# Layer 0's PSUM banks dealt out anew, and the rounding of the dense input moved from ScalarE to GpSimd

## The edit

In layer 0 the scores of a batch are issued together into banks 0 to 3, after both maxima of the batch before have been taken. The transposed scores alternate between banks 4 and 5 where they had 2 and 3; the turned maxima share bank 4 with them, and the turned normalised output shares bank 5. The product with the values, its turned form and the projected output share bank 6, and the pieces go through bank 7. New waits go with the shared banks, the residual lags by one step more, the loop has one step more, and the order within a step differs on TensorE, ScalarE and VectorE. The layer-1 loop keeps its order. In the dense stage ScalarE rounds the core's own first chunk only, GpSimd multiplies by the inverse scale, rounds and clips the other seven, and both begin after the inverse scale is there.

```diff
@@ -249,7 +249,10 @@
             stats_step = {}
             for b in range(nb if first else 0):
                 stats_step.setdefault(b - 12 if b < CB else b - 11 if b < 2 * CB else b - 8 if b < 3 * CB else b - LEAD, []).append(b)
-            LAST = nb + TL + 3
+            LAST = nb + TL + 4 if first else nb + TL + 3
+            NORM_BANK, MAX_BANK, T_BANK, OUT_BANK = (5, 4, 4, 6) if first else (7, 6, 2, 4)
+            OUT_LAG = 3 if first else 2
+            PROJECTED = bank[6][:, 3 * P:4 * P] if first else bank[7][:, S:S + D]
             X_BY_ACT, X_BY_SP = (-9, -7), (2, 6, 10, 14)
             FFN_LOAD_STEPS = (17, 18, 20, 21, 22, 24, 25, 26)
@@ -263,13 +266,13 @@
                 if not first and (b, half) == (nb - 1, 1):
                     return 4
-                return 2 * half if b < TL else 0
+                return 2 * half
             def piece_bank(c, p):
                 if first and (c, p) == (1, V_PIECE):
-                    return bank[6]
-                return bank[(0, 1, 6, 5)[p]] if first and c == 0 else bank[5]
+                    return bank[4]
+                return bank[(0, 1, 2, 5)[p]] if first and c == 0 else bank[7]
             def q_slot(c):
                 return c % 2
...
@@ -557,6 +560,23 @@
                                 ins = nc.tensor.matmul(out[:, :], WQ[:, weights, :], XNT[:, u, :], start=True, stop=True)
                             ins.then_inc(piece_mm, 1)
+                        def all_scores(b):
+                            c = b // CB
+                            u, tok = q_slot(c), slice(b % CB * S, (b % CB + 1) * S)
+                            wait(pe, maxed, 2 * b)
+                            if b == 0:
+                                pe.wait_ge(low, low_order[0, Q_PIECE] + 1)
+                            if b % CB == 0:
+                                pe.wait_ge(kept, order[c, Q_PIECE] + 1)
+                                spread_done(pe, c)
+                            for g in range(NG):
+                                rows = slice(R * g, R * (g + 1))
+                                ins = nc.tensor.matmul(bank[g], HL[rows, u, q_hi, tok], KD[rows, u, :, tok],
+                                                       start=True, stop=True, tile_position=(rows.start, 0))
+                                if g % 2:
+                                    ins.then_inc(s_mm, 1)
                         def scores(b, half):
                             c = b // CB
...
@@ -588,28 +604,39 @@
                             u, tok = q_slot(c), slice(b % CB * S, (b % CB + 1) * S)
                             if g == 0 and b == 0:
-                                pe.wait_ge(maxed, 2 * TL if first else 2 * (nb - 1))
+                                if first:
+                                    pe.wait_ge(kept, order[1, V_PIECE] + 1)
+                                    pe.wait_ge(biases_made, 1)
+                                else:
+                                    pe.wait_ge(maxed, 2 * (nb - 1))
                             wait(pe, exped, b * NG + g - 1)
+                            if first and g == 0:
+                                wait(pe, m_kept, min(b + TL - 1, nb))
+                            if first and g == 1:
+                                wait(pe, of_kept, b - 2)
                             if not first:
-                                nc.tensor.matmul(bank[2 + g % 2], identb, maskT, start=True, stop=False)
+                                nc.tensor.matmul(bank[T_BANK + g % 2], identb, maskT, start=True, stop=False)
                             if g == 0:
                                 if b % CB == 0:
                                     pe.wait_ge(prob_in[u], 16 * NPROB * (c // 2 + 1))
                                 pe.wait_ge(m_in[b % 2], 16 * (b // 2 + 1))
-                            nc.tensor.matmul(bank[2 + g % 2], KP[u][0:MROW + 1, g, tok], QD[u][0:MROW + 1, g, :, tok],
+                            nc.tensor.matmul(bank[T_BANK + g % 2], KP[u][0:MROW + 1, g, tok], QD[u][0:MROW + 1, g, :, tok],
                                              start=first, stop=True).then_inc(st_mm, 1)
                         def turn_maxima(b):
                             pe.wait_ge(maxed, 2 * b + 2)
                             wait(pe, m_kept, b)
-                            wait(pe, normed, b - TL)
+                            if first:
+                                wait(pe, exped, (b + 1 - TL) * NG + 3)
+                            else:
+                                wait(pe, normed, b - TL)
                             if first and b == 0:
                                 pe.wait_ge(kept, order[1, V_PIECE] + 1)
                             if first and b == 0:
                                 pe.wait_ge(clips_in, 16 * len(clip_loads))
-                            nc.tensor.matmul(bank[6][0:H, 0:S], M[:, b % 2, :], identb, start=True,
+                            nc.tensor.matmul(bank[MAX_BANK][0:H, 0:S], M[:, b % 2, :], identb, start=True,
                                              stop=True).then_inc(m_turned, 1)
                         def product_v(b):
@@ -617,6 +644,9 @@
                             if b == 0:
                                 pe.wait_ge(otz, 1)
                             wait(pe, ot_kept, b)
+                            if first:
+                                wait(pe, normed, b)
+                                wait(pe, added, b - 2)
                             for half in range(2):
                                 pe.wait_ge(exped, b * NG + 2 * half + 2)
                                 for j in range(2):
...
@@ -633,7 +663,8 @@
                         def turn_out(b):
                             pe.wait_ge(ot_kept, b + 1)
-                            wait(pe, m_kept, min(b + TL + 1, nb))
+                            if not first:
+                                wait(pe, m_kept, min(b + TL + 1, nb))
                             wait(pe, normed, b)
@@ -643,14 +674,18 @@
                         def turn_normed(b):
                             pe.wait_ge(normed, b + 1)
-                            wait(pe, added, b)
-                            if first and b == 0:
-                                pe.wait_ge(biases_made, 1)
-                            nc.tensor.transpose(bank[7][:, 0:S], OQ[:, b % 2, :], identf).then_inc(of_turned, 1)
+                            if first:
+                                pe.wait_ge(exped, min((b + 3) * NG, nb * NG))
+                            else:
+                                wait(pe, added, b)
+                            nc.tensor.transpose(bank[NORM_BANK][:, 0:S], OQ[:, b % 2, :], identf).then_inc(of_turned, 1)
                         def project_out(b):
                             pe.wait_ge(of_kept, b + 1)
-                            nc.tensor.matmul(bank[7][:, S:S + D], OF[:, b % 2, :], WO[:, L, :],
+                            if first:
+                                pe.wait_ge(normed, min(b + 2, nb))
+                                wait(pe, added, b)
+                            nc.tensor.matmul(PROJECTED, OF[:, b % 2, :], WO[:, L, :],
                                              start=True, stop=True).then_inc(proj, 1)
                         def turn_biases():
...
+                        for s in range(START, LAST if first else START):
+                            t_, o = s - TL, s - TL - 1
+                            if alive(s):
+                                all_scores(s)
+                            if s == 0:
+                                pe.wait_ge(otz, 1)
+                            if s == 1:
+                                turn_biases()
+                            elif 0 <= s < TL:
+                                warm(WARM_FILL, bank[6][:, 3 * P:4 * P])
+                            if alive(t_):
+                                scores_T(t_, 0)
+                                scores_T(t_, 1)
+                            if s == LAST - 2:
+                                warm(WARM_END[3])
+                            if alive(o - 2):
+                                project_out(o - 2)
+                            if alive(o):
+                                product_v(o)
+                            if alive(t_):
+                                scores_T(t_, 2)
+                            if 0 < s < TL:
+                                warm(WARM_FILL, bank[6][:, 3 * P:4 * P])
+                                turn_maxima(s - 1)
+                            if alive(t_):
+                                scores_T(t_, 3)
+                            for c, p in at_step.get(s, []):
+                                piece(c, p)
+                            if s in (-8, -7):
+                                warm(WARM_PIECE)
+                            if s == LAST - 4:
+                                pe.wait_ge(kept, len(PIECES))
+                                pe.wait_ge(low, len(LOWS))
+                                warm(WARM_END[1])
```

(130 more changed lines are left out.)

11 lines of the change are left out of this document (4 added, 7 removed).

## What the kernel has to compute

```python
# x: (32, 128, 128) f32, ctx: the same. Per batch: 16 heads of 8.
x = x + attention(layernorm(x), ctx, ctx)          # layer 0, softmax(q k^T / sqrt(8)) v, then Wo
x = x + quantised_ffn(layernorm(x))                # layer 0, dense, inner 352
x = x + causal_attention(layernorm(x), ctx, ctx)   # layer 1
x = x + moe(layernorm(x))                          # layer 1: 16 experts, top 4, and a shared one

def act_fake_quant(x, clip):                       # one scale for the whole tensor
    scale = sigmoid(clip) * max(abs(x)) / 127
    return clip_to(round(x / scale), -128, 127) * scale

def quantised_ffn(x):
    xq = act_fake_quant(x, clip_x)
    h = act_fake_quant(silu(xq @ wq_gate.T) * (xq @ wq_up.T), clip_down)
    return h @ wq_down.T
```

## Baseline

| what | before |
|---|---|
| median, 3 runs | 293.58 us |
| profiled execution: time, span of the slowest core | 295.55, 293.7 us |
| spans of the 8 cores | 288.4 to 293.7 us |
| PE, DVE, ACT, POOL busy share | 91%, 77%, 65%, 53% |
| scores for the maxima, 144 MATMUL, mean of one | 388 ns |
| maxima, 72 TENSOR_REDUCE, mean of one | 1217 ns |
| exponentials, 144 ACTIVATE, mean of one | 601 ns |
| maxima turned for two batches in succession, start | 105.11, 109.44 us |

### One profiled run, no edit

How to read it: one execution, slowest core, us unless ns; L and a number is a source line. 1 busy time by engine, 2 the same in 40 slices (tenths; PEclk the granted TensorE clock), 3 DMA queues, 4 the chain that set the end, 5 groups by cost and what they waited for, 6 DMA issues and landing times. The chain is left out here.

```text
span 293.7 us, 6897 instructions; the slowest of 8 cores (288.4 to 293.7 us)
## 1 busy us (share of the span) xinstructions
PE 267.2 (91%) x2430; PEld 160.0 (54%) x2430; DVE 225.8 (77%) x467; ACT 192.2 (65%) x404; POOL 155.7 (53%) x213
## 2 busy tenths in 40 slices
PE   8889799799999999999998987668899898999995
PEld 8654455546656565665654684225783356644442
DVE  4588689859999999989898774999659415778663
ACT  6237687757878787787877549997213573556653
POOL 8169808128869797897881513655037001207771
PEclk9999999979999999999999999999999999999999
DMA  6775665827385564556410000000003000000000
GB/s 125 193 189 134 173 165 146 146 83 189 93 226 152 147 168 124 173 160 181 113 56 4 2 0 2 1 0 0 3 0 108 2 2 2 3 0 1 0 2 36
DMA packets 26004, 24.27 MB, mean 83 GB/s; under 512 B 4145, under 2 KB 23794, under 8 KB 25970
## 3 DMA queue, kind: packets, MB, share of 16 engines
q1 hardware_dynamic: 21072, 18.91, 24.0%
q0 software_dynamic: 1008, 3.34, 5.1%
q10 hardware_dynamic: 3890, 1.57, 2.3%
HBM read 16.33 MB, written 7.34 MB: 81 GB/s over the span
## 5 line engine op out<-in xcount | busy, mean ns | idle before, releaser
L909 DVE TENSOR_REDUCE M<-PS 128x8 bf16<-128x1024 f32 x72 | 87.3, 1217 | 9.7 <-PE PS L581 9.3
L784 ACT ACTIVATE PT<-PS 128x512 f32<-128x512 f32 x144 | 82.4, 601 | 14.2 <-PE PS L600 13.7
L600 PE MATMUL PS<-QDW,KPB 97*128 97x512 f16 x144 | 54.5, 387 | 3.9 <-DMA QDW<-MT 3.3
L1081 PE MATMUL PS<-onesf 128*128 128x128 f32 x286 | 40.7, 290 | 1.4 <-DVE onesf L1069 1.1
L627 PE MATMUL PS<-PT,VR 128*25 128x128 f32 x1152 | 39.3, 276 | 0.0
L1081 PEld LDWEIGHTS PS<-onesf 128*128 128x128 f32 x286 | 37.0, 203 | 3.6 <-issue 2.3
L581 PE MATMUL PS<-KD,HL 32*128 32x512 f16 x144 | 28.1, 388 | 3.7 <-DVE M L909 2.5
L627 PEld LDWEIGHTS PS<-PT,VR 128*25 128x25 f32 x1152 | 29.6, 104 | 2.2 <-issue 1.7
L600 PEld LDWEIGHTS PS<-QDW,KPB 97*128 97x128 f16 x144 | 13.4, 97 | 26.4 <-issue 18.6
L1534 POOL TENSOR_TENSOR HLE<-HE,HH 128x512 f16<-128x512 f32 x15 | 17.3, 1157 | 19.2 <-ACT HH L1650 19.0
L438 POOL TENSOR_SCALAR NWT<-STATS 128x4 f32<-128x4 f32 x14 | 2.7, 195 | 42.7 <-DVE KD L888 26.4
(11 more groups left out here) (223 smaller groups left out, 578.0 us busy)
## 6 DMA issues: line engine op xcount, KB each, us to landing
k_scratch<-HL SPq DMA_DIRECT2D x27, 128.0 KB, 3.7
q_scratch<-HL SPq DMA_DIRECT2D x27, 128.0 KB, 3.8
KPB<-k_scratch SPq DMA_DIRECT2D x9, 384.0 KB
QDW<-q_scratch SPq DMA_DIRECT2D x36, 96.0 KB
CX<-in_ctxT SPq DMA_DIRECT2D x9, 256.0 KB, 3.7
X<-in_x SPq DMA_DIRECT2D x6, 256.0 KB, 4.7
w_raw<-in_w POOLq DMA_DIRECT2D x6, 256.0 KB, 4.6
w_raw<-in_w POOLq DMA_DIRECT2D x3, 320.0 KB, 3.8
```

The costliest lines, as they stand in the source:

```text
L600: nc.tensor.matmul(bank[2 + g % 2], KP[u][0:MROW + 1, g, tok], QD[u][0:MROW + 1, g, :, tok], start=first, stop=True).then_inc(st_mm, 1)
L784: nc.scalar.activation(PT[:, b % 2, g, :], bank[2 + g % 2], ACT.Exp, scale=SCALE).then_inc(exped, 1)
L909: nc.vector.tensor_reduce(M[:, b % 2, 2 * HG * half:2 * HG * (half + 1)], PS[:, at:at + 1024].rearrange("p (h t) -> p h t", t=S), AX.X, AL ...
L1081: nc.tensor.matmul(at, onesf[:, :], onesf[:, :], start=True, stop=True)
```

## Measured

The edit cost 4.5% of the run time.

| | before | after |
|---|---|---|
| median | 294.5 us (293.57 to 295.59, 4 runs) | 308.91 us (305.69 to 323.53, 4 runs) |
| profiled execution, time | 295.55 us | 309.69 us |
| spans of the 8 cores | 288.4 to 293.7 us | 301.5 to 307.9 us |
| DVE, ACT busy on the page's core | 225.8, 192.2 us | 225.1, 187.0 us |

The ratio is 1.045, with a 95% interval of 1.035 to 1.056: the kernel became slower. The medians count every run, and the ratios leave out runs in which cores were held up at a lower granted clock (the share of TensorE's full clock), as the one of 323.53 us here with four cores near 0.90; so it is the ratios that compare the kernels.

What follows compares the result with a forecast made beforehand. VectorE was taken to bound layer 0's steady attention and ScalarE the dense stage; gains of 3 us (steady) and 1.8 us (dense), less 1 us after the last scores, nearly 4 us, gave 290.0 us, range 286.5 to 294.5.

Steps and rivals of the forecast that it cites:

- VectorE sets the pace: Layer 0's attention, steady stretch: VectorE is the limit, busy 18.71 of 20 us, its work per batch untouched.
- I take 3 us of gain in the steady steps: Layer 0's steady steps: 3 us gained from VectorE's idle time, 4.2 us waiting for scores and 3.1 for turned output.
- The new wait of the transposed scores for the copies of the turned maxima and of the normalised output: Banks 4 and 5, on ScalarE: after the fourth exponential both must be copied before the next two transposed scores.
- The waits of VectorE for the scores would vanish: Layer 0's attention: with all four scores issued at once, most of 4.2 us of waits in 90 us should vanish.
- The strongest way to the other side: Shared-bank chain (exponential, turn, copy, transposed scores) exceeds VectorE's step: 0.2 us in some 28 steps, near 298 us; slower 0.13.
- The steps after the last scores would give back 1 us: Some three steps paced by ScalarE's exponentials: the new wait and the added step lose about 1 us.
- the wait for the fourth exponential: Banks 4 and 5: turned maxima and normalised output pass only after it; with the added step, about 1 us lost at the end.
- The dense stage would gain 1.8 us: Moving 0.63 us of rounding per chunk from full ScalarE to GpSimd gains 0.24 us in about six chunks, perhaps 1.8 us altogether.
- the 0.4 us for the earlier start: Dense stage: the earlier start of the first chunks raises the gain from 1.4 us to perhaps 1.8 us.

## Looking back

### Why the prediction was wrong

The forecast was 290.0 us with a range of 286.5 to 294.5, and a chance of 0.13 for slower; the kernel took 308.9 us, 1.045 times the time before.

The main cause: in the steady loop of layer 0's attention, the new order and shared banks put ScalarE's DMA issue for the maxima row into a ring that runs through TensorE and ScalarE and comes back to the same banks. ScalarE copied the turned maxima, spent 0.51 us on the issue, idle for 0.64 us, and only then copied the turned normalised output that TensorE needed out of bank 5 to go on. With that issue alone moved behind the next copies, the stretch from the 5th to the 28th batch (from ScalarE's copy of the one's product with the values to that of the other's) fell from 106.2 to 98.3 us, where it had been 99.4 us before the change, and the kernel from 308.9 to 300.9 us, from 1.045 to 1.020 times the time before. That is the whole loss of the steady steps and slightly more. Whether not sharing bank 5 in these steps would have opened the ring as well was not run.

Point by point:

- *"VectorE sets the pace", and from its waits "I take 3 us of gain in the steady steps".* This is the step that failed. The stretch from the 5th to the 28th batch grew by 6.7 us over 23 steps, from 4.32 to 4.62 us each, where the forecast had it 3 us shorter. VectorE was busy 18.71 of 20 us before the change, and TensorE more, 19.66 us, which the prediction passed over; and a nearly full engine sets the pace only as long as no ring between the engines is longer. The new wait of the transposed scores for the copies of the turned maxima and of the normalised output was named in the prediction, but it stood in the sum of the steady steps at nothing. In the changed kernel's trace the ring that it closes takes 4.72 us in a step with a large piece, 3.4 us of it on TensorE. The 0.51 us of the DMA issue are part of it and aren't counted as busy in the profile; before the change the issue lay under an exponential, where it cost nothing.
- *The waits of VectorE for the scores would vanish.* They did. From 60 to 150 us the profile has no more of the 4.2 us. It gave nothing, since VectorE then waited for ScalarE's copies instead, 7.9 us, until the DMA issue was moved (2.2 us).
- *The strongest way to the other side: the chain through the shared banks becomes longer than VectorE's step, 0.2 us more in 28 steps, near 298 us.* The direction and the size came about (0.29 us), at a chance of only 0.13, but the chain as it was named was not too long by itself: with the turn, the copies and the shared banks in place and only the DMA issue hidden, the loop was as fast as before. What made it too long is the issue between the two copies, which the prediction did not name, so its 0.2 us came close to the measured size by luck. The Trainium skill (PSUM — Partial Sum Buffer, PSUM bank collisions raise a hardware error) says to guard PSUM by bank, or by bank and 32-partition quadrant, rather than by address. That is why results of different stages in one bank bring waits even where their columns differ; no run here tried them without.
- *The first steps were in no term of the sum.* They cost 5.7 us (1.3 and 4.45). The maxima are now turned at the end of a step and not early in it, so their row of 4 KB has less time and, in the first chunk, is issued behind the bulk loads of the second: TensorE waited 3.27 us for it on the slowest core. With the maxima turned at the start of steps 3 to 6, the stretch from the 1st to the 5th batch fell from 21.8 to 18.1 us (17.3 before), though the stretch ahead of it grew by 2.1 us. A part of the 4.45 us is TensorE's clock: the two cores whose granted clock stayed at 1.00 took 18.6 and 18.8 us, the six others 20.9 to 23.7 us. By an estimate from the granted clock (0.92 over 22.07 us on one of them, 0.85 over 23.23 us on another) the lower clock accounts for at most 1.6 to 3.5 us there; longer waits for the row, 2.6 to 4.1 us against 1.5 and 1.6 us, account for more of it. The Trainium skill (DMA: Bandwidth & Descriptors, Issuing engines are not separate DMA queues) says that transfers begun by different engines run on the same 16 DMA engines and interleave. The 7.5 us from ScalarE's issue of this row to its use, behind SyncE's loads, agrees.
- *The steps after the last scores would give back 1 us.* They gave back 3.6 us (2.7 and 0.95). The shared bank 5 is part of it: with the normalised output turned into a bank that is free by then, which lifts the wait for the fourth exponential, the one that the prediction named, and the wait of the next transposed scores for the copy, the stretch from the 28th to the 32nd batch fell from 15.85 to 14.56 us. The other 1 us there, and the 0.95 us from there to the dense stage's inverse scale, are open. The shared bank 6, in which a product waits for the division of the one before, and the extra step are left as candidates that no run took apart.
- *The dense stage would gain 1.8 us.* It gained 1.45 us. The period of 3.30 us became 3.04, where VectorE is full, and with this part alone the kernel took 292.3 us, a ratio of 0.9935. The mechanism was right, only the 0.4 us for the earlier start did not come: taking 0.63 us of each chunk from ScalarE, which was full, is worth only the distance to VectorE, the next one.

What is left unexplained besides: a part of the 1.3 us by which the stretch from the first maxima to ScalarE's first copy of a product with the values grew. The three cores whose granted clock stayed at 1.00 there took 17.0 us, where all eight had stayed at 1.00 before and taken 16.0 to 16.9 us; the five at 0.90 or 0.91 took 17.5 to 18.5 us. With the DMA issue late and the maxima of batches 3 to 5 turned early the stretch was 2.0 us longer than before in the median, and the kernel took 298.1 us.

### What to carry to other kernels

When banks or buffers are dealt anew, write down the ring that each shared buffer closes, sum it over all the engines from the rows, and count the issue of a DMA on a compute engine as work. Such an issue should follow the copy that others wait for and lie under a long instruction of its own engine. An instruction that moves from the beginning of a step to its end takes that time from the DMA behind it, and in the first steps may put a small transfer behind large ones. The busy time of the fullest engine does not tell how long a step must take: once all engines get emptier together, look for a ring.

### What the runs showed of the hardware that was not expected

TensorE's clock fell to its lower level behind gaps that the waits for the row made. Two windows of the changed kernel (core 3), with from:to and length in us, the busy us of PE, PEld, DVE, ACT and POOL (with their instructions), the granted clock, the DMA share and GB/s:

```profile
42.00:45.00 3.00, 0.00 (x0) 0.00 (x1) 2.76 (x4) 0.64 (x2) 2.01 (x6) 1.00 0.38 131
45.50:47.80 2.30, 2.30 (x36) 1.51 (x35) 0.00 (x0) 1.03 (x2) 2.22 (x3) 0.52 0.00 0
```

and the product of one batch in a step at the upper level and in the step behind the wait:

```profile
38.16 1.07 PE L657 MATMUL PS<-PT,VR 128*25 128x128 f32 x32
...
45.88 1.92 PE L657 MATMUL PS<-PT,VR 128*25 128x128 f32 x32
```

TensorE did nothing from 42 to 45 us, and right after that it ran at a granted clock of 0.52, which is the lower of its two levels, 1.2 GHz, but for the first moment: the product took 1.92 us where it takes 1.07. A wait of 3.27 us so cost 0.85 us more in that product alone. The kernel before kept 1.00 in the same stretch on every core. Such a gap did not always bring the clock down: with the DMA issue late, core 3 waited 2.80 us for the row, and the product behind it took 1.08 us at a granted clock of 1.00. And the fall is not the new banks' alone: with only the dense part changed, the clock fell on two cores in the first steps of the attention, behind waits of 2.70 and 1.86 us for a load.

The small transfer was as slow as large ones: from issue to landing the row of 4 KB took 2.6 us as a median on this core, as the stores of 128 KB did (2.3 and 2.6 us), and 7.3 us at worst.
